# Order of ScalarE's transposed copy and gelu, of VectorE's normalisation and maxima copy, and of GpSimd's bias sum in a three-layer fused transformer block

**Trace summary.** One profiled execution on the slowest core, in us unless ns is written; L12 is line 12 of the kernel. 1 busy time (PEld: TensorE's weight loads), 2 busy tenths in 40 slices (PEclk: granted clock), 3 DMA queues, 4 the chain that ended last, 5 costly groups with the idle time before them and its releaser, 6 DMA issues.

```text
span 2213.2 us, 67234 instructions
## 1 busy us (share of the span) xinstructions
PE 2059.5 (93%) x27146; PEld 1725.5 (78%) x27146; DVE 1453.4 (66%) x2520; ACT 1115.2 (50%) x2433; POOL 343.4 (16%) x587
## 2 busy tenths in 40 slices
PE   4689999999999999999999999999999999999987
PEld 3568888887888888888787888888878878888865
DVE  1366667666667666667666766766666676676653
ACT  0235545555555554555555555555455555555543
POOL 0111111111111111111111111111111111111110
PEclk9689999999999999999999999999999999999998
DMA  5222232222222223222222222322222222222210
GB/s 189 62 76 77 72 86 77 71 81 76 69 81 79 76 72 87 75 72 83 76 70 81 77 73 77 84 76 74 84 76 69 81 77 73 77 82 75 64 49 17
DMA packets 247441, 170.11 MB, mean 77 GB/s; under 512 B 20704, under 2 KB 236960, under 8 KB 247008
## 3 DMA queue, kind: packets, MB, share of 16 engines
q1 hardware_dynamic: 247136, 165.81, 26.4%
HBM read 59.56 MB, written 8.65 MB: 31 GB/s over the span
## 4 chain that ended last, share of the span: by engine, by line
PE 52%; issue 26%; ACT 10%; DVE 6%; POOL 4%; DMA 1%; SPq 0%; POOLq 0%; ACTq 0%; DVEq 0%
PE ps_y L691 11%; PE ps_y L789 10%; PE ps_x L718 6%; PE ps_y L779 5%; PE ps_y L706 5%; PE ps_y L699 5%; ACT L474 3%; PE ps_y L758 3%; ACT prob L465 3%; PE ps_y L763 3%; DVE hn L581 2%; POOL xb L386 2%; ACT hT L474 2%; ACT xT L417 2%; POOL rstd L393 2%
## 5 line engine op out<-in xcount | busy, mean ns | idle before, releaser
L465 ACT ACTIVATE prob<-ps_x 128x1024 f32<-128x1024 f32 x384 | 372.3, 1022 | 529.3 <-PE ps_x L718 529.3
L536 DVE RECIPROCAL rsum<-ps_y 128x256 f32<-128x256 f32 x192 | 337.5, 1758 | 400.1 <-PE ps_y L763 400.1
L545 DVE TENSOR_REDUCE nm<-ps_x 128x16 f32<-128x2048 f32 x192 | 438.3, 2283 | 14.6 <-PE ps_x L676 14.6
L457 ACT ACTIVATE q<-ps_y,cols 128x128 f32<-128x128 f32 x384 | 119.9, 364 | 469.3 <-PE ps_y L691 469.3
L393 POOL TENSOR_TENSOR rstd<-ve,eps_pow 128x1 f32<-128x1 f32 x192 | 104.3, 543 | 1478.0 <-DVE ve L575 1478.0
L691 PE MATMUL ps_y<-xT,w_q 128*128 128x128 f32 x1536 | 225.7, 291 | 34.0 <-ACT xT L417 32.7
L779 PE MATMUL ps_y<-mlpT,w_fc 128*128 128x128 f32 x2048 | 255.3, 279 | 1.0 <-ACT mlpT L417 0.9
L779 PEld LDWEIGHTS ps_y<-mlpT,w_fc 128*128 128x128 f32 x2048 | 249.3, 196 | 4.9 <-ACT mlpT L417 1.5
L789 PE MATMUL ps_y<-w_fc,hT 128*128 128x256 f32 x1024 | 243.1, 380 | 2.5 <-ACT hT L474 2.5
L718 PE MATMUL ps_x<-qp,kp 17*128 17x128 f32 x6144 | 227.3, 284 | 4.2 <-DMA qp<-nmT 1.8
L691 PEld LDWEIGHTS ps_y<-xT,w_q 128*128 128x128 f32 x1536 | 188.8, 194 | 54.0 <-ACT xT L417 41.6
(11 more groups left out here) (77 smaller groups left out, 2682.2 us busy)
## 6 DMA issues: line engine op xcount, KB each, us to landing
gate<-gates_scratch SPq DMA_DIRECT2D x64, 512.0 KB, 3.9
qp<-q SPq DMA_DIRECT2D x192, 128.0 KB, 2.3
kp<-k SPq DMA_DIRECT2D x192, 128.0 KB, 2.3
qp<-q SPq DMA_DIRECT2D x192, 112.0 KB, 2.4
kp<-k SPq DMA_DIRECT2D x192, 112.0 KB, 2.4
qp<-nmT SPq DMA_DIRECT2D x768, 2.0 KB
x_in<-in_x SPq DMA_DIRECT2D x64, 128.0 KB, 2.1
c_in<-in_ctx SPq DMA_DIRECT2D x64, 128.0 KB, 2.2
```

The lines of the kernel that those rows point to most:

```text
L465: nc.scalar.activation(prob[:, :, 2 * t:2 * t + 2, :], x_of[:, :, 2 * t:2 * t + 2, :], ACT.Exp, scale=SCALE).then_inc(done[l], 1)
L536: nc.vector.reciprocal(flat(rsum[:, :, :]), Y1[:, D:2 * D]).then_inc(sum_inverted[l], 1)
L545: nc.vector.tensor_reduce(nm[slot % 2][:, :].rearrange("p (c g) -> p g c", g=G), x_of, AX.X, ALU.max, negate=True).then_inc(max_done[l], 1)
```

**Starting point.**

| what | value |
|---|---|
| time, median of 3 runs (lowest to highest) | 2214.74 us (2214.09 to 2215.74) |
| time of the profiled execution | 2215.32 us |
| its span | 2213.2 us |
| TensorE matmul busy | 2059.5 us (93%) |
| VectorE busy | 1453.4 us (66%) |
| ScalarE busy | 1115.2 us (50%) |
| GpSimd busy | 343.4 us (16%) |
| granted TensorE clock, share of full | 0.985 |
| TensorE idle before the x transposes (L747) until `hn` (L581) | 57.5 us, 69 times |
| TensorE idle before the projections (L691) until `xT` (L417) | 32.7 us, 61 times |
| TensorE idle before the attention products (L758) until `prob` (L465) | 2.1 us, 4 times |
| ScalarE table loads at the gelu (L474) | 82.1 us, 64 times |

**Task.**

```python
x = x + attend(ada_ln(x) @ Wq, ada_ln(ctx) @ Wkv) @ Wp          # layer 0, cross
x = x + g_sa * (attend(qkv of ln(x)*(1+sc_sa)+sh_sa) @ sa_proj) # layer 1, self
x = x + attend(ln(x) @ q_w, ctx @ kv_w) @ ca_proj               # layer 2, cross
h = gelu((ln(x)*(1+sc_ff)+sh_ff) @ fc1_w + fc1_b)               # 256 -> 1024
x = x + g_ff * (h @ fc2_w + fc2_b)                              # 1024 -> 256
```

**Patch.** On ScalarE, the copy of the transposed residual into `xT` (`transposed_copy`) goes ahead of gelu's first half instead of between the two halves. This differs only in slot 1, where both are present. On VectorE, `normalize` goes ahead of `max_copy`. On GpSimd, the sum of the residual and the next bias (`xb`) gets two more waits: for `hn` of the same slot and, in slot 2, for the normalised input of the next sequence.

```diff
@@ gpsimd, norm_step
                 pool.wait_ge(x_ready[l], n + 1)
+                pool.wait_ge(h_ready[l], n + 1)
+                if task_i(slot + 1) is not None:
+                    pool.wait_ge(in_h_ready, task_i(slot + 1) + 1)
                 bias = (gate[n % 4][:, 1, :], rows[:, RCA, :], gate[n % 4][:, 3, :])[l]
                 nc.gpsimd.tensor_tensor(xb[n % 5][:, :], xres[s][:, :], bias, ALU.add).then_inc(xb_ready[l], 1)
@@ scalar, slot loop
                 if task_i(slot) is not None:
                     inputs_copy(slot, task_i(slot))
-                if task_fc1(slot) is not None:
-                    gelu(task_fc1(slot), 0)
                 if task_a(slot):
                     transposed_copy(slot, *task_a(slot))
                 if task_fc1(slot) is not None:
+                    gelu(task_fc1(slot), 0)
                     gelu(task_fc1(slot), 1)
@@ vector, slot loop
                     v_copy(slot, *task_b(slot))
+                if task_a(slot):
+                    normalize(slot, *task_a(slot))
                 if task_c(slot):
                     max_copy(slot, *task_c(slot))
-                if task_a(slot):
-                    normalize(slot, *task_a(slot))
```

**Forecast.** TensorE was taken to bound the kernel, with two waits per round counting; 23 us lost at slot 1's end minus 11 us gained in slot 0 made about 12 us longer, 2226 us, range 2214 to 2235 us.

**After the run.** Change in run time: +0.85%.

| | before | after |
|---|---|---|
| median time | 2215.24 us (2214.09 to 2215.9) | 2235.0 us (2229.46 to 2236.7) |
| profiled execution, time / span | 2215.32 / 2213.2 us | 2229.46 / 2227.3 us |
| TensorE idle before the x transposes until `hn` | 57.5 us | 30.6 us |
| TensorE idle before the projections until ScalarE | 32.7 us (`xT`) | 60.1 us (`hT`) |
| a round of three slots, mean of 15 | 32.60 us | 32.96 us |

The change made the kernel slower: the ratio is 1.0085, with a 95% interval of 1.0067 to 1.0104. The 15 rounds run from 1009.15 to 1498.10 us before and from 1001.77 to 1496.15 us after, by the starts of the scores; 0.36 us a round over some 63 rounds is 23 us. The profiled execution after is the shortest of its four, and its start-up was shorter as well: its 17th group of scores began at 243.45 us, against 249.92 us before, so its span shows only 14 us of the difference.

A forecast was written before the change was run, and what follows sets the result against it.

The forecast's parts named there:

- the loss at the end of slot 1: Before slot 2's q and k projections: the table load and gelu's first half now follow xT; 0.36 us later, 23 us.
- the gain in slot 0: Attention products: hn ends 0.39 us earlier, but the second exponential lets only about 0.17 us a round reach TensorE, 11 us.
- the split of the attention products at half of their 1.08 us busy time: Slot 0 before the change: second half of the products starts at about 1007.82, half of 1.08 us after 1007.28.
- the sum: Whole kernel: 23 us lost minus 11 us gained, about 12 us longer, 2226 us.
- The way to a faster kernel that the forecast named: Slot 0 gives its whole 0.39 us (25 us), gelu's end costs only 0.2 us (13 us): about 2203 us; faster 0.10.
- the earlier `hn` of slots 1 and 2: Slots 1 and 2: gives nothing, because the transposes stand behind an MLP half on TensorE.
- GpSimd's later sum: GpSimd's sum of residual and next bias, behind hn: needed only slots later, so it costs nothing.

**Why the prediction was right.**

In each round of three slots two waits of TensorE count: in slot 0 for `hn`, the normalised residual that VectorE writes and TensorE transposes, and at the start of slot 2, where it projects q and k, for what ScalarE makes at the end of slot 1.

The main cause of the longer time: copying `xT` ahead of gelu's first half makes TensorE start the projections of slot 2 about 0.42 us later in each round of three slots. The kernel before with that order alone took 2235.64 us against 2213.11 us, a loss of 22.5 us. The rest of the change, alone, took 2210.09 us and so gives 3.0 us back.

**Point 1: the loss at the end of slot 1.** The forecast was that the projections need both results, `xT` and the bank `Y0` that gelu's first half reads, so that no order saves work, and that the new order adds the wait for the transposes, while the table load no longer runs beside the transposes: 0.36 us a round, 23 us. The mechanism was right, and the size a little too small. The trace shows ScalarE idle for 0.25 us, then `xT`, load and gelu one after another, and 3.80 us from the start of the x transposes to the projections, against 3.38 us before: 0.42 us a round and not 0.36. The missing 0.06 us is the hand-over to TensorE, which the forecast took to be the same: the projections began 0.05 us after the end of `xT` before, and 0.12 us after the end of gelu's first half now (1.26 us after its start; the work itself took 1.14 us before). Two runs show the two halves of it. With a one-column gelu put ahead of `xT`'s copy, so that the table load came straight after the exponentials, the changed kernel took 2216.6 us, 3.5 us more than the kernel before instead of 19.8 us more, and TensorE's wait fell from 0.97 to 0.71 us. With gelu's first half reading the bank of its second half, as much work as before but without TensorE's wait for it, the changed kernel took 2176.12 us, 37 us less than the kernel before. That the forecast loss of 23 us lies so close to the 22.5 us measured is partly luck: in the profiled executions ScalarE's order alone made a round 0.41 us longer (33.01 us against 32.60 us) and the way from the 17th to the last group of scores 25.8 us longer, and a start-up that was 2.1 us shorter (17th group at 247.81 us against 249.92 us) hid some of it.

**Point 2: the gain in slot 0.** The forecast was that `hn`, no longer beside GpSimd's sum, ends 0.39 us earlier, and that the attention products behind it gain only 0.17 us of that, 11 us in all, because their second half needs the second exponential. (The times it gives, 1007.82 less 1007.62 us, make 0.20 us; it does not say where the other 0.03 us went.) The first half holds: `hn` takes 0.41 us instead of 0.78 us and the attention products start 0.39 us earlier. The term that was mis-sized is the second: VectorE's and GpSimd's part alone gained 3.0 us, not 11. The step that failed is the split of the attention products at half of their 1.08 us busy time. The 32 weight loads take 0.81 us, and the loads of the next group began 0.80 us after their start, so the products advance faster than their busy time says. The second half began not 0.54 but about 0.40 us after the first, 0.05 us behind the end of the exponential, which is also the distance in the kernel after. So next to nothing was there to be gained: measured from the start of the exponentials, the next group of weight loads began after 2.39 us in the kernel before and after 2.35 us in the kernel after, a gain of 0.04 us. With the second exponential cut to half of its columns, the same part gained 23.6 us (2161.22 us against 2184.78 us without it), which is the whole 0.38 us a round; the exponential is what held it.

**Point 3: the sum.** The forecast was 2226 us, 12 us longer, with 2214 to 2235 us as its range; the kernel took 2235.0 us, 19.8 us longer, on the upper end of the range, and two of its four executions lay above; that the median still fell inside is luck. The miss is the gain of slot 0, 3.0 us instead of 11; the loss was forecast at 23 us and measured at 22.5 us. The way to a faster kernel that the forecast named, with the exponential holding the products back less than reckoned, came out the other way: it held them back almost wholly.

**Point 4: what was set at nothing.** The forecast set two things at nothing: the earlier `hn` of slots 1 and 2, and GpSimd's later sum. Neither shows: with both and the old order of ScalarE the kernel was 3.0 us faster than before, 0.06 us a round, of which slot 0 explains 0.04 us. In slot 0 the new place alone did not matter either: `hn` starts 0.38 us after the exponentials began in the kernel after and 0.39 us in the kernel before, both times within 0.06 us of the end of `rstd`, which it needs. What made it end earlier is the sum that moved out of its way; this was read from the traces; the one without the other was not run.

**What to carry to other kernels.**

When two results of one engine are both needed before the next stage may start, moving one of them forward saves nothing by itself; list every wait of the consumer, the release of a shared buffer too, before counting an earlier result as a gain. A table load belongs where its engine waits anyway: here it lay in the shadow of the transposes, and the move took it out. An earlier start is worth no more than the slack up to the next wait of the same group, and for the many small matmuls here that slack had to be read from the weight loads, not from the matmuls' busy time.

**What the runs showed of the hardware.**

VectorE's `tensor_scalar` from SBUF to SBUF (128x256, float32) takes 0.78 us when a GpSimd `tensor_tensor` of 0.72 us has begun 0.09 us ahead of it, and 0.39 to 0.41 us with GpSimd idle. The Trainium skill, page "SBUF — State Buffer", section "Who interferes with whom", says that such an operation can use the port pair that VectorE shares with GpSimd, and that whichever starts second blocks until the first is done. The trace agrees that the two collide. The delay is smaller than a full repeat would give: started anew at the end of the sum at 1006.70 us, `hn` would have ended near 1007.1 us, and it ended at 1006.85 us (GpSimd's spans in the profile are rough).

The switch of ScalarE's table costs 1.28 us and hardly more: in the kernel after, the copy of `xT` ends at 1021.59 us, the load runs from 1021.61 to 1022.89 us, and gelu starts at 1022.90 us. The Trainium skill, page "ScalarE: Activation LUTs", section "What ACT_TABLE_LOAD costs", gives about 1283 ns for the load, which the trace confirms, and about 1380 ns more for a drain, of which the trace shows nothing.

A table load stands ahead of the wait of the activation that needs it. In the kernel after, the load for the exponentials of a slot 2 runs from 1027.41 to 1028.69 us, and the exponentials start at 1030.84 us, after 2.15 us of waiting for the transposed scores.
